# Two zero products ahead of the opening, values that wait for their own weights, and half of the value evictions on ScalarE

## The diff under test

VectorE first sets one buffer to zero, and TensorE multiplies it with itself twice before it waits for its constants. Centers and variances of the opening use other banks (2 to 5 for centers, 6 and 7 in turn for variances), so that banks 0 and 1 are free for values. VectorE writes norm 1 straight to `ng`. TensorE issues the first two values after the third variance, waiting for `wv` alone, and waits for the other weights and for all norms after the eighth value. In every group ScalarE evicts values 4 to 7 and VectorE values 0 to 3, each with a semaphore of its own.

```diff
-    (2 * NT, ["v_done", "v_evac"]),
+    (2 * NT, ["v_done"]),
+    (NT, ["v_evac", "v_evac2"]),
...
-            sp.dma_start(wv[:, :], ins["wv"]).then_inc(S["wqkv_in"], 16)
-            sp.dma_start(wq[:, :], ins["wq"]).then_inc(S["wqkv_in"], 16)
-            sp.dma_start(wk[:, :], ins["wk"]).then_inc(S["wqkv_in"], 16)
+            sp.dma_start(wv[:, :], ins["wv"]).then_inc(S["wv_in"], 16)
+            sp.dma_start(wq[:, :], ins["wq"]).then_inc(S["wqk_in"], 16)
+            sp.dma_start(wk[:, :], ins["wk"]).then_inc(S["wqk_in"], 16)
...
+        WARM = stack[:, 0, 0, :]
+        def first_center(g):
+            return bank[g + 1]
+        def first_var(g):
+            return bank[7 - g % 2]
...
-            pe.wait_ge(S["const_in"], 16)
-            for g in range(1, NG + 1):
+            def center_first(g):
                 pe.wait_ge(S[f"x_in_{g}"], 16)
-                center_group(g, group(x, g), g - 1)
-                if g >= 2:
-                    variance_group(g - 1, lnsq[:, g - 2, :], NG + g - 2)
-            variance_group(NG, lnsq[:, NG - 1, :], 2 * NG - 1)
-            pe.wait_ge(S["ln_normed"], 2)
-            pe.wait_ge(S["masks_in"], 16)
-            pe.wait_ge(S["wqkv_in"], 48)
-            pe.wait_ge(S["wfeat_in"], 16)
-            pe.wait_ge(S["wo_in"], 16)
-            pe.wait_ge(S["esel_in"], 16)
+                pe.matmul(first_center(g)[:, :], center, group(x, g), start=True, stop=True).then_inc(S["ln_centered"], 1)
+            def variance_first(g):
+                pe.wait_ge(S["ln_squared"], g)
+                if g > 2:
+                    pe.wait_ge(S["ln_logged"], g - 2)
+                pe.matmul(first_var(g)[:, :], mean, lnsq[:, g - 1, :], start=True, stop=True).then_inc(S["ln_var"], 1)
...
+                elif k < NT + 2:
+                    pe.wait_ge(S["v_evac"], NT * g + k - 1)
                 else:
-                    pe.wait_ge(S["v_evac"], 8 * g + k - 1)
+                    pe.wait_ge(S["v_evac2"], NT * g + k - NT - 1)
...
                     if p == 0:
-                        pe.wait_ge(S["v_evac"], 8 * g + 7 + s)
+                        pe.wait_ge(S["v_evac2"], NT * g + NT - 1 + s)
...
-            for k in range(2 * NT):
+            pe.wait_ge(S["warm_ready"], 1)
+            for _ in range(2):
+                pe.matmul(bank[PROJ[0]][:, :], WARM[:, 0:P], WARM, start=True, stop=True)
+            pe.wait_ge(S["const_in"], 16)
+            center_first(1)
+            center_first(2)
+            variance_first(1)
+            center_first(3)
+            variance_first(2)
+            center_first(4)
+            variance_first(3)
+            pe.wait_ge(S["wv_in"], 16)
+            values(1, 0)
+            values(1, 1)
+            variance_first(4)
+            for k in range(2, 2 * NT):
                 values(1, k)
             pe.wait_ge(S["ln_normed"], NG)
+            pe.wait_ge(S["masks_in"], 16)
+            pe.wait_ge(S["wqk_in"], 32)
+            pe.wait_ge(S["wfeat_in"], 16)
+            pe.wait_ge(S["wo_in"], 16)
+            pe.wait_ge(S["esel_in"], 16)
...
+            def values(g, k):
+                if k == NT:
+                    act.wait_ge(S["av_done"], 16 * g)
+                act.wait_ge(S["v_done"], 8 * g + k + 1)
+                t, hv = k % NT, H // 2
+                act.activation(v_aug[:, t, hv:H, 0:HD], bank[PROJ[k % 2]][:, :].rearrange("p (h e) -> p h e", h=hv),
+                               ACT.Identity).then_inc(S["v_evac2"], 1)
...
                     exps(p, 1)
-            attend_group(1, False)
+                if not final:
+                    for k in range(NT, 2 * NT):
+                        values(g + 1, k)
+            for k in range(NT, 2 * NT):
+                values(1, k)
+            attend_group(1, False, False)
...
-            attention_input(1)
             attention_input(2)
...
+            dve.memset(WARM, 0.0).then_inc(S["warm_ready"], 1)
...
-            for g in range(1, NG + 1):
+            def norm_first(g):
                 dve.wait_ge(S["ln_rstd"], g)
-                dve.tensor_tensor(group(nrm, g), bank[g - 1][:, :], lnr[:, g - 1, :], ALU.mult).then_inc(S["ln_normed"], 1)
+                dst = ng[:, :] if g == 1 else group(nrm, g)
+                dve.tensor_tensor(dst, first_center(g)[:, :], lnr[:, g - 1, :], ALU.mult).then_inc(S["ln_normed"], 1)
+                if g == 1:
+                    dve.wait_ge(S["ln_normed"], 1)
+                    dve.sem_inc(S["ng_ready"], 1)
...
-                    if p == NP + 1 and ahead:
-                        values(g + 1, 4)
...
-                    if p == NP + 1 and ahead:
-                        values(g + 1, 5)
-                        values(g + 1, 6)
-                        values(g + 1, 7)
...
-            for k in range(2 * NT):
-                values(1, k)
+            norm_first(1)
+            norm_first(2)
+            values(1, 0)
+            values(1, 1)
+            norm_first(3)
+            values(1, 2)
+            norm_first(4)
+            values(1, 3)
```

More of the change, by code:

```diff
@@ L75 @@
 SEMS = [
-    "masks_in", "x_in_1", "x_in_2", "x_in_3", "x_in_4", "wqkv_in", "wfeat_in", "wo_in", "const_in",
+    "masks_in", "x_in_1", "x_in_2", "x_in_3", "x_in_4", "wv_in", "wqk_in", "wfeat_in", "wo_in", "const_in",
     "keys_in", "vals_in", "wrwkv_in", "vec_in", "rgate_in", "wgu_in", "wdn_in", "esel_in", "gates_out", "spread_0", "spread_1", "spread_2", "spread_3",
     "ln_centered", "ln_squared", "ln_var", "ln_logged", "ln_rstd", "ln_normed", "const_ready",
-    "ones_ready", "ng_ready", "v_done", "v_evac", "proj_done", "stack_odd", "stack_even", "odd_copied",
+    "ones_ready", "ng_ready", "v_done", "v_evac", "v_evac2", "warm_ready", "proj_done", "stack_odd", "stack_even", "odd_copied",
     "feat_done", "feat_exp", "score_done", "masked", "av_done", "den_ready", "ynormed", "yt_done", "yt_copied",
@@ L913, in _ @@
                 act.wait_ge(S["ln_centered"], g)
-                act.activation(lnsq[:, g - 1, :], bank[g - 1][:, :], ACT.Square).then_inc(S["ln_squared"], 1)
+                act.activation(lnsq[:, g - 1, :], first_center(g)[:, :], ACT.Square).then_inc(S["ln_squared"], 1)
                 for i in ([g - 1] if g < NG else [g - 1, g]):
@@ L917, in _ @@
                         act.wait_ge(S["ln_var"], i)
-                        act.activation(lnr[:, i - 1, :], bank[NG + i - 1][:, :], ACT.Ln,
+                        act.activation(lnr[:, i - 1, :], first_var(i)[:, :], ACT.Ln,
                                        bias=eps).then_inc(S["ln_logged"], 1)
@@ L924, in _, with attend_group @@
             PROJ, FEAT, OUT = (0, 1), (2, 3), 7
-            def attend_group(g, side):
+            def values(g, k):
[5 more added lines that the diff above has]
+                               ACT.Identity).then_inc(S["v_evac2"], 1)
+            def attend_group(g, side, final):
                 def squares(p, s):
@@ L954, in attend_group @@
                     exps(p, 1)
-            attend_group(1, False)
+                if not final:
[4 more added lines that the diff above has]
+            attend_group(1, False, False)
             with act.Fori(1, NG - 1) as j:
-                attend_group(j + 1, True)
-            attend_group(NG, True)
+                attend_group(j + 1, True, False)
+            attend_group(NG, True, True)
             def ln0_affine(j):
@@ L1440, in copy_gates @@
                 dve.tensor_copy(gt[0:E, :], bank[b][0:E, :]).then_inc(S["gt_copied"], 1)
-            for g in range(1, NG + 1):
+            def norm_first(g):
                 dve.wait_ge(S["ln_rstd"], g)
-                dve.tensor_tensor(group(nrm, g), bank[g - 1][:, :], lnr[:, g - 1, :], ALU.mult).then_inc(S["ln_normed"], 1)
+                dst = ng[:, :] if g == 1 else group(nrm, g)
[3 more added lines that the diff above has]
+                    dve.sem_inc(S["ng_ready"], 1)
             PROJ, SC, AV, YT, OUT = (0, 1), 4, 5, 6, 7
             def values(g, k):
-                dve.wait_ge(S["av_done"], 16 * g - (8 if k < NT else 0))
+                if k == 0:
+                    dve.wait_ge(S["av_done"], 16 * g - 8)
                 dve.wait_ge(S["v_done"], 8 * g + k + 1)
-                t, half, hv = k % NT, k // NT, H // 2
-                dve.tensor_copy(v_aug[:, t, half * hv:(half + 1) * hv, 0:HD],
+                hv = H // 2
+                dve.tensor_copy(v_aug[:, k, 0:hv, 0:HD],
                                 bank[PROJ[k % 2]][:, :].rearrange("p (h e) -> p h e", h=hv)).then_inc(S["v_evac"], 1)
```

## The computation

```python
def _favor_plus(x, W):
    sq = 0.5 * jnp.sum(x * x, axis=-1, keepdims=True)
    return jnp.exp(x @ W - sq) * INV_SQRT_NF

def heads(W):
    return (x @ W).reshape(Bb, Tt, H, HD).transpose(0, 2, 1, 3)
q, k, v = (heads(Wq), heads(Wk), heads(Wv))       # H = 16 heads of HD = 64
qp = _favor_plus(q, W_feat)
kp = _favor_plus(k, W_feat)
y = _causal_linear_attention(qp, kp, v)           # num / den, causal
y = y.transpose(0, 2, 1, 3).reshape(Bb, Tt, H * HD)
return y @ Wo
...
x = x + _L0_attn_ref(_layernorm(x, axis=-1), ...)  # x: 8 x 256 x 128
```

## Where the time went without the edit

| what | before |
|---|---|
| median of 3 runs | 959.83 us (959.75 to 960.96) |
| profiled execution, its own time | 959.76 us |
| its span in the trace | 958.0 us |
| TensorE busy | 920.9 us (96%) |
| VectorE busy | 642.0 us (67%) |
| ScalarE busy | 449.4 us (47%) |
| GpSimd busy | 93.9 us (10%) |
| chain that ended last, TensorE's share | 82% |

### One profiled run, no edit

How to read it: one execution, slowest core, us unless ns; L and a number is a source line. 1 busy time by engine, 2 the same in 40 slices (tenths; PEclk the granted TensorE clock), 3 DMA queues, 4 the chain that set the end, 5 groups by cost and what they waited for, 6 DMA issues and landing times.

```text
span 958.0 us, 11330 instructions
## 1 busy us (share of the span) xinstructions
PE 920.9 (96%) x3178; PEld 487.7 (51%) x3178; DVE 642.0 (67%) x1287; ACT 449.4 (47%) x746; POOL 93.9 (10%) x87
## 2 busy tenths in 40 slices
PE   6999999999999999998999999999999999999998
PEld 2566656666566656666444444433433433434443
DVE  3555566556655567555544396799899999856665
ACT  3433233331533323332111134789798788874221
POOL 0000000000000000000000001133232232501000
PEclk9999999999999999999999999999999999999999
DMA  9200000000000000300355530000000000042333
GB/s 352 108 1 1 1 0 5 1 1 1 0 3 0 0 0 15 77 1 1 101 143 147 139 83 5 1 1 1 0 1 0 1 0 1 1 90 57 77 86 93
DMA packets 17504, 38.19 MB, mean 40 GB/s; under 512 B 2416, under 2 KB 2672, under 8 KB 16944
## 3 DMA queue, kind: packets, MB, share of 16 engines
q1 hardware_dynamic: 17456, 37.61, 14.3%
HBM read 36.16 MB, written 1.44 MB: 39 GB/s over the span
## 4 chain that ended last, share of the span: by engine, by line
PE 82%; DVE 6%; ACT 5%; issue 4%; DMA 1%; SPq 1%; POOL 0%; DVEq 0%; ACTq 0%; POOLq 0%
PE bank L384 11%; PE bank L392 6%; PE bank L502 6%; PE bank L509 5%; PE bank L376 5%; PE bank L649 4%; PE bank L638 3%; PE bank L595 3%; PE bank L772 3%; PE bank L754 3%; PE bank L424 3%; PE bank L407 3%; PE bank L406 3%; PE bank L760 3%; PE bank L394 3%
## 5 line engine op out<-in xcount | busy, mean ns | idle before, releaser
L940 ACT ACTIVATE feat<-bank 128x512 f32<-128x512 f32 x128 | 75.7, 596 | 178.6 <-PE bank L384 178.4
L384 PE MATMUL bank<-stack,wfeat 128*128 128x512 f32 x256 | 127.5, 603 | 0.7 <-DVE stack L1469 0.7
L1475 DVE TENSOR_TENSOR scores<-bank,consts 128x384 f32<-128x384 f32 x128 | 71.0, 555 | 55.9 <-PE bank L394 53.3
L392 PE MATMUL bank<-feat 128*128 128x256 f32 x256 | 83.8, 409 | 4.7 <-DVE scores L1475 4.7
L931 ACT ACTIVATE stack<-bank 64x512 f32<-64x512 f32 x64 | 37.8, 590 | 89.6 <-PE bank L376 89.6
L1564 DVE SCALAR_TENSOR_TENSOR hh<-bank,gb 128x512 f32<-128x512 f32 x64 | 44.1, 690 | 45.6 <-PE bank L502 44.7
L392 PEld LDWEIGHTS bank<-feat 128*128 128x128 f32 x256 | 40.4, 189 | 57.4 <-issue 36.8
L638 PE MATMUL bank<-wk,wrwkv 128*128 128x512 f32 x128 | 63.3, 617 | 4.6 <-ACT feat L1078 4.3
L502 PE MATMUL bank<-nrm,wmoe 128*128 128x512 f32 (+1 forms) x128 | 65.8, 600 | 0.0
L1481 DVE TENSOR_SCALAR den<-bank 128x4 f32<-128x4 f32 x64 | 10.3, 161 | 81.8 <-PE bank L407 81.8
L509 PE MATMUL bank<-hh,wmoe 128*128 128x512 f32 x128 | 64.5, 594 | 0.6 <-DVE hh L1564 0.6
(11 more groups left out here) (185 smaller groups left out, 1745.6 us busy)
## 6 DMA issues: line engine op xcount, KB each, us to landing
gb<-gates SPq DMA_DIRECT2D x96, 256.0 KB, 4.1
wrwkv<-in_wrwkv_dram SPq DMA_DIRECT2D x1, 3328.0 KB, 20.0
wgu<-in_wgu_dram SPq DMA_DIRECT2D x1, 1088.0 KB, 21.7
x<-in_x_dram SPq DMA_DIRECT2D x4, 256.0 KB, 4.1
wmoe<-in_keys_dram SPq DMA_DIRECT2D x1, 1024.0 KB, 10.8
wmoe<-in_vals_dram SPq DMA_DIRECT2D x1, 1024.0 KB, 12.6
out_dram<-x SPq DMA_DIRECT2D x4, 256.0 KB, 6.2
wdn<-in_wdn_dram SPq DMA_DIRECT2D x1, 576.0 KB, 21.8
```

The lines of the kernel that those rows point to most:

```text
L384: pe.matmul(bank[FEAT[f % 2]][:, :], wfeat[:, h, :], stack[:, s, h, :], start=True, stop=True).then_inc(S["feat_done"], 1)
L392: pe.matmul(bank[SC][:, 0:T], fk[:, b * T:b * T + P], fq[:, b * T:(b + 1) * T], start=True, stop=True)
L940: act.activation(feat[:, p % 2, (f // 2) % 2, f % 2, :], bank[FEAT[f % 2]][:, :], ACT.Exp).then_inc(S["feat_exp"], 1)
L1475: dve.tensor_tensor(scores[:, i, :], bank[SC][:, 0:3 * P], causal, ALU.mult).then_inc(S["masked"], 1)
```

## Timing with the edit

New time over old: 0.9931, so faster.

The changed kernel takes 951.89 us (median of 6 runs, 950.12 to 953.5), against 958.91 us for the kernel before (median of 6, 955.88 to 960.96). The ratio is 0.9931, with a 95% interval of 0.9918 to 0.9944: faster by 0.69%, about 6.6 us. The profiled execution took 952.09 us and has a span of 950.3 us.

What follows compares the result with a forecast made beforehand. The prediction took TensorE in the opening to be bound by order, not by work. It summed 959.8 - 5.1 (opening) - 1.5 (boundaries) = 953.2 us and forecast 953.3 us, range 951.9 to 955.3.

Steps and rivals of the forecast that it cites:

- the values waited for all four norms: Opening of the kernel before: values wait for all four norms and the last small weight, until 16.85, after 2.62 us idle.
- The opening's term: Opening: values wait for norm 1 and their own weight only; first projection at 19.7 instead of 24.83, 5.1 us earlier.
- the first value at 11.3: Opening: norm 1 near 10.1 us, then TensorE's remaining centers and variances, so the first value at 11.3 us.
- the zero products make the first center run in 1.0 us: Opening: zero products take about 3.7 us from about 1.2; first center runs in about 1.0 us instead of about 2.1.
- The boundaries' term: Three group boundaries: the residual add comes earlier without the last value evictions on VectorE; 3 x 0.5, about 1.5 us.
- the gain reaches the end: Behind the first projection: TensorE is 96% busy, so the 5.1 us should reach the end.
- The way to slower: Norms pushed back 3.7 us, leaving 1.4 of opening's gain; ScalarE evictions hold up three boundaries 1.2 us each: 962.0 us.

## Looking back

### Why the prediction was right, and where its terms were off

The prediction gave 953.3 us, a gain of 6.5 us in two terms, 5.1 in the opening and 1.5 at the boundaries between groups. Measured is a ratio of 0.9931, about 6.6 us. Both mechanisms were there, but that the sum came so close is luck: the traces show 4.1 and 2.3 us, so one term was too large by 1.0 and the other too small by 0.8.

**The main cause** is that the first group's values no longer wait for every weight of the attention: the first value starts at 12.37 us instead of 16.85, and the first projection at 20.73 instead of 24.83, which is 4.1 us. With that wait put back in the changed kernel, about 5.6 of the 6.6 us went (ratio 0.9989); some 3.2 of them are lost even in runs with the same granted clock (0.996), the rest because TensorE also lost its clock in the idle time. But the moved wait is not enough: alone in the kernel before it measured 0.9999. There VectorE evicts the values only behind the fourth norm, which after a slow start of TensorE began at 17.50. With zero products added the fourth norm began at 15.21, and the same kernel measured 0.9979, a gain of 2 us. The remaining 1.85 us of the first projection come with the changed order of norms and values, their other banks, norm 1 written straight to `ng` and ScalarE's evictions of group 1; which of these gives what was not measured.

The prediction said that the values waited for all four norms. In the kernel before TensorE waits for two there; what held the first value until 16.85 was the last small weight. The fourth norm counts on VectorE, ahead of the evictions.

**The opening's term was too large**: 5.1 us forecast, 4.1 measured. The step that failed is the first value at 11.3. The prediction let the zero products make the first center run in 1.0 us; in the changed kernel's trace it began at 5.04 and ScalarE's square of it at 7.14, as slow as before (4.91 and 7.06), and norm 1 came at 10.60 instead of 10.1. The other half is TensorE's own work. The first variance began at 8.08, and from there five products ran back to back until 12.37. Where the first center did run fast, in the kernel with the wait put back (start at 5.28), norm 1 began at 10.18, as forecast, but the third variance, which stands ahead of the first value, only at 11.09. At the 0.86 us of these products the first value could have begun at 11.95 at the earliest, which is an estimate. The eight values then took 8.4 us to the first projection, as forecast.

**The zero products' effect varies from run to run.** TensorE became fast between 5 and 8 us in the four profiled kernels that have them, and at about 8 or about 11 us in the profiled executions without them. Taken out of the changed kernel, the median was 953.84 us, about 2 us more, with overlapping intervals; the first projection moved by 0.1 us in the trace in which TensorE was fast from 8.2 us, and by 2.2 in the one in which it was slow until about 11. In the old order with the wait moved the intervals are just apart. How much of the changed kernel's gain is theirs is settled only to between nothing and 4 us, the spread of the two intervals. The Trainium skill ("TensorE: Matmul & The Clock Gate", Part 1, "The HAM clock gate") says that the array is slow by default, that activity releases it, and that the number of slow instructions at the start differs between runs of one kernel. The traces here agree: six and three whole slow instructions in two executions of the kernel without zero products.

**The boundaries' term was too small**: 1.5 us forecast, 0.82 + 0.76 + 0.70 = 2.3 measured. The mechanism was right: with VectorE's evictions put back for groups 2 to 4, the wait for the residual add returned (0.53 us twice, then 0.33), and the kernel measured 0.9964. The step that failed is the size, which was read from the idle time alone, 0.53 us at each boundary; the third wait was in fact only 0.33. From the first projection to the centering the kernel before took 1.66 us at the first boundary and the changed one 0.95, which is 0.71. A recorded matmul of 512 columns is 0.59 us long, while in an unbroken row the next one starts 0.43 us after it, so its tail hides part of a wait. The rest, 0.1 us or so, is the projection's own wait for the last eviction: it starts 1.87 us behind the last two values before and 1.72 after.

**That the gain reaches the end** held: at the last output product of the attention the changed kernel was 5.7 us ahead, and runs with the same granted clock (0.996) are 6.0 us apart. The traces' spans differ by 7.7 us because the execution before had the clock at 0.97 in two later stretches, in code that the change does not touch.

**The way to slower** that the prediction named, norms that move back and ScalarE's evictions that hold up the next group's squares, did not come about. The values' weight was there in time, norm 1 began at 10.60 instead of 10.95, and at the first boundary the last of ScalarE's evictions ended at 127.32, before the next group's centering began at 127.47.

### What to carry to other kernels

In this kernel, splitting a wait that covers several loads gained only where what stood behind it in another engine's order could also move up (0.9999 without, 0.9979 with). So look at which engine's queue the first consumer joins. A cheap instruction can be worth moving to a half-idle engine even at about the same speed (evictions of 0.60 us there, 0.69 here), when the busy engine's order puts a critical one behind it. Size such a gain by the distance between starts, not by the idle time that the profile names.

### What the runs showed of the hardware

Products of zeros count as work for TensorE's clock. With 3.4 us of them in front, the first real pair took 1.10 us in one kernel (start at 5.28), against 1.9 for a slow pair; it was fast in two of the four profiled kernels with zero products and slow in all four profiled executions without them. During 3.3 us without a matmul the granted clock fell to 0.50 (1.2 GHz), and the next two values took 3.75 us instead of 1.88.

At the very start the column of the granted clock reads 1.00 even where instructions stand 0.86 us apart, twice the later 0.43. The stretch of the changed kernel's zero products shows it (busy us of PE, PEld, DVE, ACT and POOL, granted clock, DMA share, GB/s):

```profile
1.00:3.00 2.00, 1.54 (x2) 0.84 (x3) 0.74 (x5) 1.03 (x1) 0.00 (x0) 1.00 0.49 128
```

Later in the span the same spacing has 0.50 beside it. In the opening the clock has to be read from the spacing of the instructions.
